# Perceiver layer: the context also arrives transposed, and the first turn of the slot loop runs in two halves

## What was changed

The host also passes the context transposed (2 MB more), so TensorE no longer turns it and nothing is copied out for it. The unscaled transposed context goes into the scores; the reciprocal norms are spread over rows by small matmuls (`turn_rows`), copied to SBUF by ScalarE and multiplied in by VectorE as it copies the scores. The context of the update is scaled in place by GpSimd. Loading and the first turn go by halves of the context's rows (each of both batches), and the fold and the second half's norms stand inside the first turn, which is written out; turns 2 and 3 stay a loop. Wq, Wk and the columns are loaded by ScalarE's queue. The factor 1/16 moves from the weight to the query.

```diff
+        rows_ps = [bank[3], bank[6]]
+        w_qk_ps = [bank[2][:, 0:D], bank[3][:, 0:D]]
+        combined = ((bank[4], slice(0, 512)), (bank[5][:, 0:G * P - 512], slice(512, G * P)))
...
-            def load_context(b):
-                src = ctx[b].rearrange("(p t) d -> p t d", t=MT)
-                for h in range(2):
-                    part = slice(h * MT // 2, (h + 1) * MT // 2)
-                    sp.dma_start(ctx_n[:, b, part, 0:D], src[:, part, :]).then_inc(ctx_in[b][h], 16)
+
+            def load_context(h):
+                part = slice(h * HT, (h + 1) * HT)
+                for b in range(B):
+                    src = ctx[b].rearrange("(p t) d -> p t d", t=MT)
+                    sp.dma_start(ctx_n[:, b, part, 0:D], src[:, part, :]).then_inc(ctx_in[h][b], 16)
+                sp.dma_start(ctx_t[:, h, :, :, :], ctx_turned[h]).then_inc(ctx_t_in[h], 16)
 
             load_context(0)
             sp.dma_start(aw[:, 2, :, :], attn_w[:, 2, :, :]).then_inc(wv_in, 16)
@@ -314,6 +316,9 @@
             sp.dma_start(rowv[:, :], rows.to_broadcast([P, NROWS])).then_inc(rows_in, 16)
             sp.dma_start(b2s[:, :], b2[:, :]).then_inc(b2_in, 16)
             for e in range(E):
+                if e == E - 1:
+                    sp.wait_ge(ctx_sq, HALVES)
+                    sp.wait_ge(ctx_sq_vec, HALVES)
                 sp.dma_start(w1w2[:, e, :], expert_w[e]).then_inc(expert_in[e], 16)
 
             sp.wait_ge(fin_ready, 1)
@@ -344,34 +349,40 @@
             pool.iota(iota[:, :], pattern=[[1, E]], base=0, channel_multiplier=0,
                       allow_small_or_imprecise_dtypes=True).then_inc(consts_ready, 1)
 
+            for h in range(HALVES):
+                pool.wait_ge(r_ready, h + 1)
+                for t in range(h * HT, (h + 1) * HT):
+                    for b in range(B):
+                        pool.tensor_scalar(context_tile(b, t), context_tile(b, t), r_ctx[:, b, t:t + 1], 1.0,
+                                           ALU.mult, ALU.mult).then_inc(ctx_scaled, 1)
+
         CONSTS = 4
...
         def _(act):
 
-            def context_squares(b):
-                for t in range(1, MT, 2):
-                    act.wait_ge(ctx_in[b][t * 2 // MT], 16)
-                    last = act.activation(squares_at(b, t), context_tile(b, t), ACT.Square,
-                                          accum_out=ms[:, b, t:t + 1])
+            act.dma_start(aw[:, 0:2, :, :], attn_w[:, 0:2, :, :]).then_inc(wqk_in, 16)
+            act.dma_start(colv[:, :], cols[:, :]).then_inc(cols_in, 16)
+
+            def context_squares(h):
+                for b in range(B):
+                    act.wait_ge(ctx_in[h][b], 16)
+                    for t in range(h * HT + 1, (h + 1) * HT, 2):
+                        last = act.activation(squares_at(b, t), context_tile(b, t), ACT.Square,
+                                              accum_out=ms[:, b, t:t + 1])
                 last.then_inc(ctx_sq, 1)
 
-            def context_scale(b):
-                act.wait_ge(ctx_sq, b + 1)
-                act.wait_ge(ctx_sq_vec, b + 1)
-                act.activation(rms_ctx[:, b, :], ms[:, b, :], ACT.Sqrt, scale=1.0 / D, bias=eps[:, 0:1])\
+            def context_scale(h):
+                half = slice(h * HT, (h + 1) * HT)
+                act.wait_ge(ctx_sq, h + 1)
+                act.wait_ge(ctx_sq_vec, h + 1)
+                act.activation(rms_ctx[:, :, half], ms[:, :, half], ACT.Sqrt, scale=1.0 / D, bias=eps[:, 0:1])\
                    .then_inc(ctx_rms, 1)
-                act.wait_ge(r_ready, b + 1)
-                for t in range(1, MT, 2):
-                    act.activation(ctx_n[:, b, t, 0:D], ctx_n[:, b, t, 0:D], ACT.Copy,
-                                   scale=r_ctx[:, b, t:t + 1]).then_inc(ctx_n_act, 1)
-
-            def copy_pairs(b):
-                for j in range(b * MT // 2, (b + 1) * MT // 2, 2):
-                    act.wait_ge(pair_t, j + 1)
-                    src = bank[pair_banks[j % 3]].rearrange("p (c m) -> p c m", c=C)
-                    act.activation(ctx_t[:, :, j * 2 * P:(j + 1) * 2 * P], src, ACT.Copy).then_inc(pair_act, 1)
+
+            def copy_rows(h):
+                act.wait_ge(rows_turned, h + 1)
+                act.activation(r_rows[:, h, :], rows_ps[h], ACT.Copy).then_inc(rows_out, 1)
 
             def deviation(n):
 
@@ -379,34 +390,29 @@
                 act.activation(dev[:, :], mv[:, 1:2], ACT.Sqrt, bias=eps[:, 1:2]).then_inc(dev_ready, 1)
 
             act.wait_ge(eps_ready, 3)
+            act.activation(warm[:, :], eps[:, 1:2], ACT.Sqrt, bias=eps[:, 1:2])
             deviation(1)
             context_squares(0)
+            act.wait_ge(w_qk_done, 1)
+            act.wait_ge(cols_in, 16)
+            act.activation(w_qk[:, 1, :], w_qk_ps[1], ACT.Copy, scale=colv[:, W_SLOT + 1:W_SLOT + 2])\
+               .then_inc(w_qk_act, 1)
             context_scale(0)
-            copy_pairs(0)
-            context_squares(1)
-            context_scale(1)
-
-            act.wait_ge(w_vi_done, 1)
-            act.wait_ge(cols_in, 16)
-            for src, cols_of in combined(0):
-                last = act.activation(w_vi[:, 0, cols_of], src, ACT.Copy, scale=colv[:, W_IN:W_IN + 1])
-            last.then_inc(w_vi_act, 1)
-            copy_pairs(1)
+            copy_rows(0)
...
@@ -420,12 +426,28 @@
                     act.activation(nn[:, c, :], nn[:, c, :], ACT.Tanh,
                                    bias=colv[:, B_IH + 2 * C + c:B_IH + 2 * C + c + 1]).then_inc(n_ready, 1)
 
-
             slots_rms(0)
-            with act.Fori(0, TURNS - 1) as turn:
-                softmax_and_gates(turn)
+            softmax(0, 0)
+            softmax(0, 1)
+            act.wait_ge(w_vi_done, 1)
+            for src, cols_of in combined:
+                last = act.activation(w_vi[:, 0, cols_of], src, ACT.Copy, scale=colv[:, W_IN:W_IN + 1])
+            last.then_inc(w_vi_act, 1)
+            context_squares(1)
+            context_scale(1)
+            copy_rows(1)
+            softmax(0, 2)
+            softmax(0, 3)
+            gates(0)
+            slots_rms(1)
...
-                for c in range(C):
-                    last = pe.matmul(bank[3][:, i * D:(i + 1) * D], aw[:, 0, c, i * P:(i + 1) * P],
-                                     aw[:, 1, c, :], start=(c == 0), stop=(c == C - 1))
...
-
-            def turn_pair(j):
-
-                b, t = divmod(2 * j, MT)
-                pe.wait_ge(ctx_n_vec, b * MT // 2 + t // 2 + 1)
-                pe.wait_ge(ctx_n_act, b * MT // 2 + t // 2 + 1)
-                if j >= 3:
-                    if (j - 3) % 2:
...
-                                            ctx_n[:, b, t + k, c * P:(c + 1) * P], ident[:, :])
-                last.then_inc(pair_t, 1)
+            def turn_rows(h):
+                pe.wait_ge(r_ready, h + 1)
+                for i in range(HT):
+                    for b in range(B):
+                        t = h * HT + i
+                        last = pe.matmul(rows_ps[h][b * K:(b + 1) * K, i * P:(i + 1) * P],
+                                         r_ctx[:, b, t:t + 1].to_broadcast([P, K]), ident[:, :],
+                                         start=(i == 0), stop=True, skip_group_check=True)
+                last.then_inc(rows_turned, 1)
 
             def combine(i):
-
-                for dst, cols_of in combined(i):
+                for dst, cols_of in combined:
                     for c in range(C):
                         last = pe.matmul(dst, aw[:, 2, c, i * P:(i + 1) * P], gw[:, 0, c, cols_of],
                                          start=(c == 0), stop=(c == C - 1))
                 last.then_inc(w_vi_done, 1)
 
...
-            pe.wait_ge(wv_in, 16)
-            pe.wait_ge(wih_in, 16)
-            combine(0)
-            pe.wait_ge(w_qk_out, 1)
-            combine(1)
-            for j in range(PAIRS // 2, PAIRS):
-                turn_pair(j)
-            pe.wait_ge(whh_in, 16)
-
...
                     last.then_inc(xn_done, 1)
 
+            pe.wait_ge(w_qk_act, 1)
+            pe.wait_ge(w_qk_vec, 1)
+            query(0)
+            slot_squares(0)
+            turn_rows(0)
+            pe.wait_ge(ctx_t_in[0], 16)
+            score(0, 0)
+            score(0, 1)
+            turn_scores(0, 0)
+            turn_scores(0, 1)
+            pe.wait_ge(wv_in, 16)
+            pe.wait_ge(wih_in, 16)
+            combine(0)
+            pe.wait_ge(ctx_scaled, B * GT)
+            update(0, 0)
+            pe.wait_ge(ctx_scaled, 2 * B * GT)
+            update(0, 1)
+            turn_rows(1)
+            pe.wait_ge(ctx_t_in[1], 16)
+            score(0, 2)
+            score(0, 3)
+            turn_scores(0, 2)
+            pe.wait_ge(w_vi_act, 1)
+            combine(1)
+            turn_scores(0, 3)
+            pe.wait_ge(w_vi_vec, 1)
+            pe.wait_ge(whh_in, 16)
+            for c in range(C):
+                hidden_gate(1, z_ps, c)
+            pe.wait_ge(ctx_scaled, 3 * B * GT)
```

(254 more changed lines are left out.)

181 lines of the change are left out of this document (58 added, 123 removed).

## The program it belongs to

```python
x = x + xattn(layernorm(x), ctx)          # x: 2 x 64 x 256, ctx: 2 x 1024 x 256
x = x + mix(layernorm(x))                 # 64 x 64 weights from sin and softmax
x = x + ffn(layernorm(x))                 # 8 experts, 256 -> 1024 -> 256, top 2

def xattn(slots, P):
    Pn = P * rsqrt(mean(P * P, -1) + 1e-6) * input_norm_w
    k, v = Pn @ Wk.T, Pn @ Wv.T
    for _ in range(3):
        q = rmsnorm(slots) @ Wq.T
        scores = einsum('bkd,bmd->bkm', q, k) / 16
        attn = softmax(scores, axis=-2)                   # over the 64 slots
        attn = attn / (sum(attn, -1) + 1e-6)
        slots = gru(einsum('bkm,bmd->bkd', attn, v), slots)
    return slots
```

## Where the time went without the edit

| | |
|---|---|
| time, median of 3 (range) | 155.98 us (154.37 to 156.0) |
| span of the profiled execution | 152.0 us |
| PE busy | 128.9 us (85%) |
| ACT / DVE busy | 75.1 / 62.4 us |
| GpSimd (POOL) busy | 2.1 us in 16 instructions |
| moved from HBM | 21.69 MB |
| first score matmul of turn 1 | at 24.0 us |
| end of turn 1's update matmuls | at 34.0 us |

### One profiled run, no edit

One profiled execution on the slowest core, in us unless ns is written; L12 is line 12 of the kernel. 1 busy time (PEld: TensorE's weight loads), 2 busy tenths in 40 slices (PEclk: granted clock), 3 DMA queues, 4 the chain that ended last, 5 costly groups with the idle time before them and its releaser, 6 DMA issues.

```text
span 152.0 us, 2574 instructions
## 1 busy us (share of the span) xinstructions
PE 128.9 (85%) x877; PEld 103.3 (68%) x877; DVE 62.4 (41%) x224; ACT 75.1 (49%) x235; POOL 2.1 (1%) x16
## 2 busy tenths in 40 slices
PE   0468999999699996999922599999999999999980
PEld 0336677449564595555911299799999999999960
DVE  1356856764848738486484452210100101010114
ACT  0368664841749325583386664334434434434450
POOL 5000000000000000000000000000000000000000
PEclk9999999999999999999997559999999999999997
DMA  4899999999999960000000000000000000000000
GB/s 122 249 405 379 436 422 435 433 420 418 422 440 440 418 272 4 0 0 0 0 0 0 4 0 0 0 0 4 0 2 0 0 4 0 0 0 0 4 0 35
DMA packets 4441, 21.93 MB, mean 144 GB/s; under 512 B 457, under 2 KB 2769, under 8 KB 3409
## 3 DMA queue, kind: packets, MB, share of 16 engines
q1 hardware_dynamic: 4432, 21.82, 35.8%
HBM read 21.69 MB, written 0.13 MB: 144 GB/s over the span
## 4 chain that ended last, share of the span: by engine, by line
PE 75%; DVE 8%; ACT 7%; DMA 5%; issue 2%; SPq 1%; DVEq 0%; ACTq 0%
PE scores_ps L655 20%; PE gates_ps L665 18%; PE bank L560 8%; PE scores_ps L543 8%; DMA ctx_n<-in_ctx 5%; PE gates_ps L508 4%; PE scores_ps L551 3%; PE gates_ps L591 3%; PE bank L517 2%; ACT ctx_n L367 2%; PE bank L591 2%; PE bank L508 2%; ACT nn L420 1%; DVE ctx_t L722 1%; DVE st L696 1%
## 5 line engine op out<-in xcount | busy, mean ns | idle before, releaser
L655 PEld LDWEIGHTS scores_ps<-ctx_t,w1w 128*128 128x128 f32 x256 | 39.5, 199 | 3.4 <-issue 0.3
L655 PE MATMUL scores_ps<-ctx_t,w1w 128*128 128x128 f32 x256 | 40.0, 283 | 0.0
L445 ACT ACTIVATE ctx_t<-scores_ps,colv 128x128 f32<-128x128 f32 x64 | 23.4, 367 | 32.1 <-PE scores_ps L655 32.1
L665 PE MATMUL gates_ps<-w1w,ctx_t 128*128 128x256 f32 x128 | 37.7, 380 | 0.0
L921 DVE SCALAR_TENSOR_TENSOR ctx_t<-gates_ps,ctx_t 128x256 f32<-128x256 f32 x8 | 3.9, 484 | 45.7 <-PE gates_ps L665 45.7
L665 PEld LDWEIGHTS gates_ps<-w1w,ctx_t 128*128 128x128 f32 x128 | 19.6, 191 | 0.2
L406 ACT ACTIVATE attn<-scores_ps,neg_max 128x64 f32<-128x64 f32 x48 | 14.4, 312 | 5.6 <-DVE neg_max L785 5.2
L560 PE MATMUL bank<-ctx_n,attn 128*64 128x257 f32 x96 | 13.2, 396 | 0.0
L543 PE MATMUL scores_ps<-ctx_t,aw 128*64 128x256 f32 x96 | 12.3, 388 | 0.0
L406 ACT ACTIVATION_READ_ACCUMULATOR attn<-scores_ps,neg_max 128x1 f32 x48 | 9.7, 203 | 0.0
L560 PEld LDWEIGHTS bank<-ctx_n,attn 128*64 128x64 f32 x96 | 5.2, 135 | 5.0 <-DVE attn L792 4.5
(11 more groups left out here) (144 smaller groups left out, 154.8 us busy)
## 6 DMA issues: line engine op xcount, KB each, us to landing
w1w<-in_expert_w SPq DMA_DIRECT2D x8, 2048.0 KB, 29.8
ctx_n<-in_ctx SPq DMA_DIRECT2D x4, 512.0 KB, 8.3
gw<-in_gru_w SPq DMA_DIRECT2D x2, 768.0 KB, 10.0
aw<-in_attn_w SPq DMA_DIRECT2D x1, 512.0 KB, 3.9
rowv<-in_rows SPq DMA_DIRECT2D x1, 260.0 KB, 8.7
aw<-in_attn_w SPq DMA_DIRECT2D x1, 256.0 KB, 7.2
xs<-in_x SPq DMA_DIRECT2D x1, 128.0 KB, 2.1
out<-ctx_t SPq DMA_DIRECT2D x1, 128.0 KB, 1.7
```

What stands on the lines that cost most here:

```text
L445: act.activation(h_t[:, n % 4, :], bank[n % 4][:, 0:T], ACT.Gelu, bias=colv[:, B1 + n:B1 + n + 1]).then_inc(gelu_done, 1)
L655: last = pe.matmul(bank[n % 4][:, 0:T], w1w2[:, e, c * FF + f * P:c * FF + (f + 1) * P], xf_t[:, c, :], start=(c == 0), stop=(c == C - 1))
L665: last = pe.matmul(bank[4 + e % 2][:, 0:D], h_t[:, n % 4, :], w1w2[:, e, o:o + D], start=(f == 0), stop=(f == FC - 1))
```

## On the chip

The kernel now needs 1.6% more time.

The changed kernel takes 158.0 us (median of 4, 157.63 to 158.32) against 155.9 us before (154.37 to 156.0, 4 runs): ratio 1.0162, 95% interval 1.0113 to 1.021. Ratios in this text compare the quick executions of each kernel alone and need not be the quotient of the two medians (here 1.013). The profiled spans are 156.1 and 152.0 us; they stand further apart than the medians (4.1 against 2.1 us), as the profiled execution of before is one of its quickest (its other recorded spans go from 152.0 to 155.6 us).

What follows compares the result with a forecast made beforehand. It took TensorE as nearly the limit up to turn 1's update end; 1 to 3 us less work was to cancel against idling of 1.5 to 2 and about 1.5 us, giving 156.0 us, range 153.0 to 159.0.

Steps and rivals of the forecast that it cites:

- the likeliest case: Whole kernel: time within 1% of before, given a chance of 0.42.
- gain and loss: Up to turn 1's update end: 1 to 3 us less TensorE work against idling of 1.5 to 2 and about 1.5 us.
- The end of turn 1's update: End of turn 1: expected at about 34 us, within 2.5 us either way, against 33.97 before.
- That an early start of the scores is worth little by itself: Turn 1: starting scores before 24.02 us gains little, as TensorE is already busy 5.63 of 6 us between 18 and 24.
- The net work of TensorE: Up to turn 1's update end: transposes of 4.8 us removed, sixteen norm-spreading matmuls of 2 to 4 added; net 1 to 3 less.
- The wait in the middle: Middle of turn 1: TensorE idles 1.5 to 2 us while the second half's norms stand behind ScalarE.
- The second wait: Turn 1, ahead of the last updates: TensorE idles about 1.5 us behind VectorE's copy of the second fold.
- GpSimd as the strongest danger: Update of turn 1: sixteen scalings over 1.5 us each hold both halves, giving 160 us; slower by over 1% had chance 0.30.
- Turns 2 and 3 as before: After turn 1: turns 2 and 3 and the rest stay as they are.
- The experts' weights: Loading of the experts: the context's extra 2 MB delay them by about 5 us, which they have to spare.

## Review

### Why the prediction was right and where it failed

**The outcome.** The kernel became 1.6% slower (158.0 against 155.9 us). The time lies in the predicted range of 153.0 to 159.0 around 156.0, but the likeliest case, no change within 1%, did not come: gain and loss did not cancel. The end of turn 1's update, put at 34 us within 2.5 either way, measured 37.81 (36.01 in an execution with a quick start, of the changed kernel with unused products at its start). That the range held the time is in part luck: the wait alone was about 2 us longer than its term and the clock behind it cost 1.5 more, and the range, 3 us to each side, was wide enough for the 2.1 us by which the medians differ.

**Main cause.** In the middle of turn 1 TensorE stands still for 3.89 us, and then runs at half its clock (granted 0.50 between 24.9 and 26.9 us). Each half's softmax columns come in two groups. The first half's second group was ready for VectorE by 19.7 us, but its normalisation stands behind the reciprocal of the second half's norms in VectorE's queue, and that reciprocal waits for ScalarE, which copies the fold, squares four tiles (1.6 us) and switches its function table (1.28 us) first. TensorE's next products are the update with this second group, and then the small ones that spread the second half's norms, so it has nothing to do. With only the order of these two queues changed, the wait was 1.12 us, the clock stayed full, turn 1's update ended at 34.05 us instead of 37.81, and the kernel took 153.1 us, a ratio to the kernel before of 0.983 (0.9734 to 0.9927). The traced executions of these two kernels, which both began slowly, took 154.54 and 157.94 us. So the change's own parts, the transposed context, the halves and GpSimd's scaling, are not what made it slower; the order of two queues was.

**Step by step.**

- *That an early start of the scores is worth little by itself*, as TensorE was busy nearly all the time before them, held in the traces: with the two queues reordered the scores began 9.2 us earlier than in the kernel before, and the update still ended level with it (34.05 against 33.97, a slow start of 1.9 us included). In the changed kernel they began 9.5 us earlier (14.56 against 24.02), and the stretch behind them grew by 13.3 us, from 9.95 to 23.25: the fold of Wv now inside it (2.60 + 2.58), the update gate's hidden part (1.16), the second spreading of norms (1.40), waits of 3.89 and 1.57, and an update group at half the clock (1.98 against 1.09, so 0.89) make 14.1; most of the other 0.8 us is scores that take 3.48 instead of 3.98.
- *The net work of TensorE, put at 1 to 3 us less*, was right at the full clock and wrong as run. The spreading of the norms measured 1.02 and 0.88 us for the two halves at the full clock, 1.9 together, against an estimate of 2 to 4, for transposes of 4.8 removed. In a kernel with a plain copy in place of ScalarE's second square root, which began quickly and whose clock stayed at 1.00, TensorE was busy for 22.84 us up to the end of the update, 2.7 less than the 25.57 before. But in the changed kernel it was busy for 26.12 us. Two stretches ran slow: the start up to the scores (the query took 2.05 us against 1.13 in other executions, the first spreading 1.68 against 1.02), and the one behind the wait.
- *The wait in the middle, put at 1.5 to 2 us,* is the term that failed: it was 3.89. The links of ScalarE's chain that had a price were near it (1.58 for the squares, put at 1.84; 1.28 for the switch, as put). The prediction gave TensorE half of the update to do meanwhile; what was missed is that VectorE's order keeps the second group of that half behind the end of the chain. With VectorE's order alone changed the wait was 2.45 us, with ScalarE's too 1.12. The Trainium skill, page "TensorE: Matmul & The Clock Gate", section "Architectural detail: the array is 16× 32×32, not 1× 128×128", calls the queues of ScalarE and VectorE strictly first in, first out; the trace agrees: VectorE took up columns ready at 19.7 us at 24.34, behind its wait.
- *The clock* was not in the sum at all, neither behind the wait nor in the slow start (about 1.9 us up to the first score). Behind the wait it fell to 0.50 of full, 1.2 GHz, after 3.89 us of idling; with TensorE kept busy by unused products in the wait, it stayed at 1.00, and the stretch from the first score to the update's end was 1.5 us shorter (21.84 against 23.37 us, both with a quick start).
- *The second wait, put at about 1.5 us behind the copy of the second fold*, measured 1.57. Drawing an update group ahead of it left 0.5 and saved 0.87 us in the trace.
- *GpSimd as the strongest danger* did not come true: 489 ns a scaling, 3.8 us a half, done at 14.1 and 28.3 us, long before the update took the last of each (from 24.9 and from 35.9 us).
- *Turns 2 and 3 as before* was nearly right: 0.31 us less each, mostly as the product that adds the epsilon takes 0.07 us on the chain instead of 0.31 in its new form. *The experts' weights*, delayed by the extra 2 MB, were covered: TensorE waited for none of them.
- *What stays open:* the part behind the third turn takes 0.85 us more in the profiled execution. Its first 5.5 us ran at a granted clock of 0.68, against 0.89 before, and its next 10 us at 0.50 against 0.55; the slower products there (such as the experts' first sixteen, 3.61 against 3.38 us) make up most of it. Why the clock was lower is not shown. Nor is it settled which executions begin slowly; the time of the slow start, about 1.9 us up to the first score (14.56 against 12.67), is a part of the 3.84 us in the profiled execution, and the reordered kernel made up for the loss with the slow start still in it.

### What to carry to other kernels

When a stage is split to overlap with its own input, write down for each queue what stands ahead of the work that another engine could use at once: an in-order queue that waits for late data also holds back what has long been ready. Price a wait of the matrix engine twice, once for its length and once for the slower clock behind it, and look for work that can fill it. A square root between exponentials costs its table switch on the chain, so put it where nobody waits, or ahead of the copies that are not needed yet.

### What the runs showed of the hardware

- The clock doesn't depend on the length of the wait alone: after 2.45 us of idling it fell to 0.53 in one kernel (VectorE normalising first), after 2.52 us it stayed at 1.00 in another (no second square root).
- At the start the granted clock reads 1.00 while matmuls take almost twice as long as in other executions: the same four matmuls of the query (eight records) took 2.05 us in four profiles and 1.13 in three. The Trainium skill, page "TensorE: Matmul & The Clock Gate", section "What's actually happening", says that the length of the slow start differs from run to run of one kernel. Each profile here is of another kernel, so none shows that directly; it fits that six of them have the same work on TensorE up to the query and still took 2.05 us four times and 1.13 twice.
- The switch of ScalarE's table cost its 1.28 us and hardly more: the square root followed it by 0.02 us, and with a plain copy in place of the square root, so without the switch, the reciprocal came 1.39 us sooner after the squares. The Trainium skill, page "ScalarE: Activation LUTs", section "What ACT_TABLE_LOAD costs", states about 2.66 us for a switch with its drain; here the measurement decides.
